# A transformer layer on eight cores: k regrouped in SBUF by GpSimd, attention's output in group order, another order of the seven products

### What is the reference?

```python
xn = _layernorm(x)                      # x: (2, 8192, 2048) float32
q, k, v = (xn @ W.T).reshape(B, S, 16, 128)        # for Wq, Wk, Wv
scores = jnp.einsum('bshd,bsgd->bshg', q, k) / math.sqrt(128)
attn = softmax(scores)                  # over the 16 heads g of the same token
s = jnp.einsum('bshg,bsgd->bshd', attn, v).reshape(B, S, E) @ Wo.T
x1 = xn @ quantize(w1).T                # w1, w2: (5632, 2048); quantize gives -1, 0, 1
x2 = xn @ quantize(w2).T
f = (sigmoid(x1) * x2) @ quantize(w3).T # w3: (2048, 5632)
return x + s * silu(f)
```

### What was edited?

- hs is gone. GpSimd copies each block of k into its room as `kg`, 16 groups of 128 contiguous elements, and the score matmuls read `kg`. The next block of k is loaded as soon as that copy is made, and the load of q is issued behind the copy.
- The tanh of a g step is made in place in `thb`, where `combine` now writes; the product with x2 is made in place in `cbh`, two buffers, and stored from there.
- Attention's output is written to `aob` with the 8 tokens of a group side by side, so that DRAM holds the tokens in group order; the epilogue's multiply reads `ss4` through a view that undoes it, and its factor 0.25 moves to the following addition.
- The seven products are made in another order; `snapshot` and `combine` follow it. The PSUM bank 0 is used by products 0 and 4 (before: 0 and 2), bank 2 by 2 and 5 (before: 3 and 5).

```diff
@@ -26,9 +26,9 @@
-LBLK = (0, 1, 4, 2, 5, 6, 3)
-RBLK = (0, 1, 5, 3, 6, 2, 4)
-PBANK = (0, 1, 0, 2, 3, 2, 4)
+LBLK = (0, 1, 2, 5, 4, 6, 3)
+RBLK = (0, 1, 3, 6, 5, 2, 4)
+PBANK = (0, 1, 2, 3, 0, 2, 4)
 AOSLOT = {4: 0, 6: 1, 5: 2, 3: 3, 2: 4, 1: 5, 0: 6}
@@ -176,12 +176,17 @@
             act[a + 8].append(("ao", i))
             if i % 4 == 3:
                 if i < 63:
-                    pool[a + 1].append(("qk", i // 4 + 1))
+                    pool[a + 1].append(("kg", i // 4 + 1))
+                    pool[a + 1].append(("ql", i // 4 + 1))
                     pool[a + 6].append(("vl", i // 4 + 1))
                 pool[a + 8].append(("aost", i // 4))
+            elif i % 4 == 1 and i < 60:
+                pool[a + 1].append(("kl", i // 4 + 1))
         self.att_end = A0 + SET_SLOTS * 63 + 8
-        pool[7 * self.gv0].append(("qk", 0))
+        pool[7 * self.gv0].append(("kl", 0))
+        pool[7 * self.gv0].append(("ql", 0))
         pool[7 * self.gv0].append(("vl", 0))
+        pool[7 * self.gv0 + 5].append(("kg", 0))
         i3 = (self.gam3_at - A0) // SET_SLOTS
         at = A0 + SET_SLOTS * i3 + 8
@@ -313,14 +318,14 @@
     NAB = 5
     ab = [atk(f"ab{i}", 112 + 8 * i, [128, 2048], F32) for i in range(NAB)]
-    hs = atk("hs", 112, [128, 4, 512], F16)
+    kg = atk("kg", 112, [128, 16, 128], BF16)
     thb = atk("thb", 116, [128, 8, 512], F16)
     lb2 = atk("lb2", 124, [128, 7, 1024], BF16)
...
     blk = {k: atk(f"blk{k}", 138 + 4 * i, [128, 128, 16], BF16) for i, k in enumerate("qkv")}
-    aob = atk("aob", 150, [128, 128, 16], BF16)
+    aob = atk("aob", 150, [128, 16, 128], BF16)
     TOP = 154
     sn = [atk(f"sn{i}", TOP + 2 * i, [128, 512], F32) for i in range(4)]
@@ -367,8 +372,9 @@
     s_cast, s_pv = sem("cast"), sem("pv")
     s_p, s_snap, s_cc = sem("p"), sem("snap"), sem("cc")
     s_cst = [sem(f"cst{i}") for i in range(2)]
-    s_th, s_hv, s_hst = sem("th"), sem("hv"), sem("hst")
-    s_ql, s_kl, s_vl = sem("ql"), sem("kl"), sem("vl")
+    s_th, s_hv = sem("th"), sem("hv")
+    s_hst = [sem(f"hst{i}") for i in range(2)]
+    s_ql, s_kl, s_vl, s_kg = sem("ql"), sem("kl"), sem("vl"), sem("kg")
     s_S, s_mx, s_ex, s_nm, s_T, s_tv, s_av, s_ao = (sem(x) for x in ("S", "mx", "ex", "nm", "T", "tv", "av", "ao"))
     s_aost, s_w3st = sem("aost"), sem("w3st")
     s_aol = [sem(f"aol{i}") for i in range(4)]
@@ -397,6 +403,7 @@
     for n_, (kd, *_r) in enumerate(subs):
         gsub_end[n_] = kidx[n_]
     THORD = (0, 1, 3, 2)
+    HSLOT = {0: 0, 2: 1, 3: 2, 1: 3}
     CCI = {0: 1, 1: 3, 3: 4, 2: 5}
     rs_done = {}
     c_ = 0
@@ -580,18 +587,29 @@
                     n = task[1]
                     _, j, s, _ = subs[n]
                     e.wait_ge(s_hv, 4 * kidx[n] + 4)
-                    e.dma_start(out=d_h[s, j], in_=hs[:]).then_inc(s_hst, 16)
-                elif what == "qk":
+                    e.dma_start(out=d_h[s, j], in_=cbh[n % 2][:]).then_inc(s_hst[kidx[n] % 2], 16)
+                elif what == "kl":
                     bl = task[1]
                     if bl == 0:
...
                         e.wait_ge(s_abd, pl.nab)
                     else:
+                        e.wait_ge(s_kg, bl)
+                    e.dma_start(out=blk["k"][:].rearrange("p (h i) r -> p h (i r)", i=8), in_=d_qkv["k"][:, :, bl * 128:(bl + 1) * 128].rearrange(
+                        "h p t -> p h t")).then_inc(s_kl, 16)
+                elif what == "kg":
+                    bl = task[1]
+                    e.wait_ge(s_kl, 16 * (bl + 1))
+                    if bl > 0:
                         e.wait_ge(s_S, 4 * bl)
-                    for k, sm in (("q", s_ql), ("k", s_kl)):
-                        e.dma_start(out=blk[k][:].rearrange("p (h i) r -> p h (i r)", i=8), in_=d_qkv[k][:, :, bl * 128:(bl + 1) * 128].rearrange(
-                            "h p t -> p h t")).then_inc(sm, 16)
+                    e.tensor_copy(out=kg[:], in_=blk["k"][:].rearrange("p c r -> p r c")).then_inc(s_kg, 1)
+                elif what == "ql":
+                    bl = task[1]
+                    if bl > 0:
+                        e.wait_ge(s_S, 4 * bl)
+                    e.dma_start(out=blk["q"][:].rearrange("p (h i) r -> p h (i r)", i=8), in_=d_qkv["q"][:, :, bl * 128:(bl + 1) * 128].rearrange(
+                        "h p t -> p h t")).then_inc(s_ql, 16)
                 elif what == "vl":
                     bl = task[1]
                     if bl > 0:
@@ -602,7 +620,7 @@
                     bl = task[1]
                     e.wait_ge(s_ao, 4 * bl + 4)
                     e.dma_start(out=d_ao[:, :, bl * 128:(bl + 1) * 128].rearrange("h p t -> p h t"),
-                                in_=aob[:].rearrange("p (h i) r -> p h (i r)", i=8)).then_inc(s_aost, 16)
+                                in_=aob[:]).then_inc(s_aost, 16)
                 elif what == "w3st":
                     pi = task[1]
                     j, c = preps[pi][1]
@@ -627,7 +645,8 @@
                                 ).then_inc(s_aol[r], 16)
                 elif what == "rl":
                     s, p = task[1], task[2]
-                    e.wait_ge(s_hst, 16 * 44)
+                    for i in range(2):
+                        e.wait_ge(s_hst[i], 16 * 22)
                     if p in LATE_AFTER:
                         e.wait_ge(s_p, 7 * (pl.d0[s] - 1) + LATE_AFTER[p] + 1)
                     else:
@@ -667,17 +686,17 @@
             m = 7 * n + pos
             if pos == 0 and n > 0:
-                e.wait_ge(s_snap, 3 * n - 1)
+                e.wait_ge(s_snap, 3 * n)
             elif pos == 1 and n > 0:
                 e.wait_ge(s_cc, 5 * n - 4)
-            elif pos == 2:
+            elif pos == 2 and n > 0:
+                e.wait_ge(s_cc, 5 * n - 2)
+            elif pos == 3 and n > 0:
+                e.wait_ge(s_cc, 5 * n - 3)
+            elif pos == 4:
                 e.wait_ge(s_snap, 3 * n + 1)
-            elif pos == 3 and n > 0:
-                e.wait_ge(s_cc, 5 * n - 2)
-            elif pos == 4 and n > 0:
-                e.wait_ge(s_cc, 5 * n - 3)
             elif pos == 5:
-                e.wait_ge(s_snap, 3 * n + 3)
+                e.wait_ge(s_snap, 3 * n + 2)
             elif pos == 6 and n > 0:
                 e.wait_ge(s_cc, 5 * n)
             if kind == "d":
@@ -702,6 +721,8 @@
                         e.wait_ge(s_nd, 2 * NDVEP * (k + 1))
                         e.wait_ge(s_np, 2 * NPOOLP * (k + 1))
                     if pos == 2:
+                        e.wait_ge(s_ts, 4 * s + 2)
+                    if pos == 4:
                         e.wait_ge(s_ts, 4 * s + 3)
                     if pos == 6:
                         e.wait_ge(s_ts, 4 * s + 4)
@@ -709,6 +730,8 @@
                 if pos < 2:
                     e.wait_ge(s_aol[pos], 16 * (s + 1))
                 if pos == 2:
+                    e.wait_ge(s_ats, 4 * s + 2)
+                if pos == 4:
                     e.wait_ge(s_ats, 4 * s + 3)
                 if pos == 6:
                     e.wait_ge(s_ats, 4 * s + 4)
@@ -726,7 +749,7 @@
                     rt = xr[:, s, RBLK[pos], i, :]
                 end = q == len(order) - 1
                 m_ = e.matmul(out=bank[PBANK[pos]][:], lhsT=lt, rhs=rt,
-                              start=(q == 0 and pos not in (2, 5)), stop=end, skip_group_check=True)
+                              start=(q == 0 and pos not in (4, 5)), stop=end, skip_group_check=True)
             m_.then_inc(s_p, 1)
         e.wait_ge(s_const, 80)
@@ -752,7 +775,7 @@
                     bl = i // 4
                     if i % 4 == 0:
                         e.wait_ge(s_ql, 16 * (bl + 1))
-                        e.wait_ge(s_kl, 16 * (bl + 1))
+                        e.wait_ge(s_kg, bl + 1)
                     if i > 0:
                         e.wait_ge(s_ex, i)
                     e.matmul(out=bank[5][:], lhsT=mkl[:], rhs=mkr[:].unsqueeze(1).broadcast_to([32, 4, 128]),
@@ -760,7 +783,7 @@
                     for g in range(4):
                         r = 4 * (i % 4) + g
                         m_ = e.matmul(out=bank[5][:, g * 128:(g + 1) * 128], lhsT=blk["q"][:, :, r],
-                                      rhs=blk["k"][:, :, r], start=False, stop=True, skip_group_check=True)
+                                      rhs=kg[:, r, :], start=False, stop=True, skip_group_check=True)
                     m_.then_inc(s_S, 1)
                 elif what == "T":
                     i = task[1]
@@ -883,34 +906,45 @@
         def combine(n, pos):
             kind, j, s, ui = subs[n]
-            out = cd if kind == "d" else (cbb[n % 2] if kind in "qkvo" else cbh[n % 2])
+            if kind == "g":
+                out = thb[:, 4 * s:4 * s + 4, :]
+            elif kind == "u":
+                out = cbh[n % 2]
+            else:
+                out = cd if kind == "d" else cbb[n % 2]
+            oc = [HSLOT[c] for c in range(4)] if kind in "gu" else range(4)
             if pos == 1:
```

(78 more changed lines are left out.)

### What does the profiler show before the change?

The page is one execution under the profiler, slowest core; times in us unless marked ns, Lnnn a source line. Parts: engine busy times, 40 slices in busy tenths (PEclk is TensorE's granted clock), DMA queues, the critical chain, the costliest instruction groups (busy, mean ns, idle before and its releaser), DMA issues.

```text
span 3007.3 us, 38681 instructions; the slowest of 8 cores (2979.8 to 3007.3 us)
## 1 busy us (share of the span) xinstructions
PE 2639.0 (88%) x12196; PEld 1185.2 (39%) x12196; DVE 1543.6 (51%) x2216; ACT 1318.5 (44%) x1862; POOL 338.4 (11%) x398
## 2 busy tenths in 40 slices
PE   4678999999988999998899989989678998578998
PEld 1223444444444444444344444434233443233443
DVE  5764444444544455565565666555563333563333
ACT  4324655655566666655566655655220111220111
POOL 4320111111000000001011011110100000100000
PEclk7789999999999999999899999999899999799999
DMA  8438999997666666557567677766645543745542
GB/s 142 98 118 268 327 321 325 321 327 244 194 200 206 202 221 219 182 164 206 165 196 201 187 198 207 211 176 190 224 149 187 173 151 126 254 151 190 172 152 96
DMA packets 161654, 604.29 MB, mean 201 GB/s; under 512 B 14896, under 2 KB 52912, under 8 KB 123568
## 3 DMA queue, kind: packets, MB, share of 16 engines
q1 hardware_dynamic: 92048, 434.82, 44.4%
q0 software_dynamic: 69408, 167.01, 20.2%
HBM read 508.18 MB, written 101.97 MB: 203 GB/s over the span
## 4 chain that ended last, share of the span: by engine, by line
PE 61%; DMA 14%; issue 11%; DVE 10%; ACT 3%; POOL 1%; DVEq 0%; SPq 0%; ACTq 0%; POOLq 0%
PE bank L728 57%; DMA wf<-wo 3%; DMA wf<-wq 2%; PE bank L762 2%; DMA d_h<-hs 2%; DMA wf<-wk 2%; DVE lb L882 1%; DMA wf<-wv 1%; DVE lb L853 1%; DMA rh<-d_h 1%; DMA blkk<-d_k 1%; ACT ab L1143 1%; DMA aop<-d_ao 1%; DVE tt L988 1%; PE bank L788 1%
## 5 line engine op out<-in xcount | busy, mean ns | idle before, releaser
L728 PE MATMUL bank<-xr,lb 128*128 128x512 f16 x7616 | 1728.4, 386 | 93.0 <-DVE lb L882 34.5
L728 PEld LDWEIGHTS bank<-xr,lb 128*128 128x128 bf16 x7616 | 749.2, 100 | 1004.5 <-issue 174.5
L728 PE MATMUL bank<-rh,l 128*128 128x512 f16 x2464 | 539.4, 382 | 23.3 <-DMA rh<-d_h 23.3
L1108 ACT COPY sn<-bank 128x512 f32<-128x512 f32 x168 | 98.8, 588 | 690.6 <-PE bank L728 690.3
L902 DVE TENSOR_TENSOR sn<-sn,bank 128x512 f32<-128x512 f32 x168 | 115.2, 686 | 505.8 <-PE bank L728 502.4
L728 PEld LDWEIGHTS bank<-rh,l 128*128 128x128 fp8e4 x2464 | 241.6, 98 | 320.8 <-issue 34.4
L728 PE MATMUL bank<-aop,lb 128*128 128x512 bf16 x896 | 215.4, 402 | 101.3 <-DVE lb L882 48.9
L1113 ACT COPY sn<-bank 128x512 f32<-128x512 f32 x168 | 98.8, 588 | 275.5 <-PE bank L728 274.9
L728 PEld LDWEIGHTS bank<-aop,lb 128*128 128x128 bf16 x896 | 89.6, 102 | 227.0 <-issue 138.0
L1100 ACT ACTIVATE lbi<-wf,sml 128x2048 int16<-128x2048 f32 x88 | 177.5, 2017 | 0.0
L1118 ACT COPY sn<-bank 128x512 f32<-128x512 f32 x168 | 101.7, 605 | 160.5 <-PE bank L728 160.3
(11 more groups left out here) (93 smaller groups left out, 2181.6 us busy)
## 6 DMA issues: line engine op xcount, KB each, us to landing
wf<-w SPq DMA_DIRECT2D x152, 1024.0 KB, 6.3
ab<-w SPq DMA_DIRECT2D x88, 1024.0 KB, 12.8
l<-d_w3p SPq DMA_DIRECT2D x112, 352.0 KB, 4.5
wf<-wo SPq DMA_DIRECT2D x32, 1024.0 KB, 8.0
wf<-wq SPq DMA_DIRECT2D x24, 1024.0 KB, 9.8
wf<-w SPq DMA_DIRECT2D x32, 768.0 KB, 5.9
d_h<-hs POOLq DMA_DIRECT2D x44, 512.0 KB, 3.9
rh<-d_h POOLq DMA_DIRECT2D x22, 1024.0 KB, 13.4
```

The costliest lines, as they stand in the source:

```text
L728: m_ = e.matmul(out=bank[PBANK[pos]][:], lhsT=lt, rhs=rt, start=(q == 0 and pos not in (2, 5)), stop=end, skip_group_check=True)
L1108: e.copy(out=sn[0][:], in_=bank[0][:]).then_inc(s_snap, 1)
```

### How fast was the old version?

| | |
|---|---|
| time, median of 3 runs | 3032.32 us (3021.53 to 3094.66) |
| span of the profiled execution | 3007.3 us, slowest of 8 cores (2979.8 to 3007.3) |
| TensorE busy | 2639.0 us (88%) |
| VectorE, ScalarE, GpSimd busy | 1543.6, 1318.5, 338.4 us |
| matmuls of the q, k, v, g, u steps | 7616, 386 ns each |
| chain that ended last | PE 61%, DMA 14%, issue 11%, DVE 10%, ACT 3% |

### Faster or slower?

The kernel now needs 3.3% less time.

| | before | after |
|---|---|---|
| time, median | 3030.89 us (5 runs, the three of above among them) | 2928.02 us |
| ratio, 95% interval | | 0.9669 [0.9629, 0.9709] |
| span of the profiled execution | 3007.3 us | 2926.5 us |
| TensorE busy in it | 2639.0 us | 2594.6 us |
| VectorE, ScalarE, GpSimd busy | 1543.6, 1318.5, 338.4 us | 1609.2, 1208.9, 403.7 us |

The kernel is 3.3% faster, 100 us of 3031. Some executions of every kernel, here one of five before and two of five after, take some per cent longer (as a rule with one die at a lower granted clock), and the ratios leave them out. The profiled executions differ by 80.8 us: 44.4 us are busy time of TensorE, 36.4 us idle time.

What follows compares the result with a forecast made beforehand. The prediction took TensorE to bound the kernel, busy 2639 us of 3007. Its terms, 47 + 55 + 25 - 10 - 7 = 110 us gained, gave 2922 us, range 2880 to 2980.

Steps and rivals of the forecast that it cites:

- Scores, 47 us forecast: 256 score products on TensorE: with k contiguous, they go from 73.7 us busy to the transposes' pace, 47 us less.
- The price of GpSimd's copy, 7 us forecast: GpSimd's sixteen copies of k, about 4.6 us each, well ahead of use; may hold VectorE up a little: 7 us.
- the forecast's slow case: GpSimd copies strided k at about 18 us each, q's load late, VectorE stalls: about 3070 us; chance of slower 0.04.
- The order, 55 us less 10 forecast: Seven products: more slack per PSUM copy takes 55 us off waits of 53.8 and 19.5; combines' burst adds some 10.
- the burst of three combines: After the sixth product, three combines (2.1 us) come in one burst: some 10 us of new waits.
- The store and aob, together 25 us forecast: Store off VectorE's path, aob output in runs of eight: 25 us off TensorE's 80.5 us of waits for tt.
- The epilogue: Strided multiply of the epilogue: should cost nothing that shows.

### Why the total came out as forecast, though two of its terms did not

The forecast was 2922 us and the measured time 2928.02: 100 us gained, 110 forecast. The main cause of the gain is that the attention stage, where TensorE alternates with VectorE and ScalarE in every set, shrank from 1257 to 1163 us; the other stages together grew by 4 us. Two parts carry most of it. The score matmuls' contiguous k took 43.8 us off TensorE's busy time, and with k strided again (and no copy) the kernel was 36 us slower. The second buffer for the product with x2 took VectorE's wait for a store off the path, and with that wait put back the kernel was 30 us slower. That the sum came within 6 us of the measured time is in part luck: the order of the products was put at 45 us net and gave 17 to 25, the store and the output's layout were put at 25 and gave 40 to 48. Waits below are TensorE's, and "median core" is the median of the eight cores.

- **Scores, 47 us forecast.** The group went from 73.7 to 29.9 us, 424 to 240 ns a matmul. The comparison with the transposes, which had an equally strided stationary operand and a contiguous moving one, gave the size: the moving operand's stride was nearly the whole cost. Right. The Trainium skill's page "SBUF — State Buffer", section "Door 1: The DMA port swizzle", says that SBUF is read at full bandwidth only with consecutive accesses in the same 16 bytes. k's elements were 32 bytes apart, and this trace agrees: 422 ns in the median against 226.
- **The price of GpSimd's copy, 7 us forecast, 4.6 us a copy.** A copy took 3.98 us, well under the 18 us of the forecast's slow case. The 16 copies cost VectorE 34 us of busy time in the attention stage (767 us on the median core, 733 without them), more than the forecast's "a little". What TensorE felt of it was not isolated. Without the copy, and with strided scores, its waits for VectorE's tt and eb (the copied transposes and the softmax weights) were 22 us shorter on the median core, 41 against 62, but slower scores shorten these waits too. The forecast also left a gain out, k's early load: without it the median core waited 12 us for k, with it 4 us for the first copy. The net of scores, copy and load is the 36 us measured, against 40 forecast.
- **The order, 55 us less 10 forecast. This step was mis-sized.** Put alone into the kernel before it gave 25 us (12 to 37); taken out of the changed kernel it cost 17 us. The waits for ScalarE's copies did fall, from 74 to 29 us on the median core with the order alone, but the waits for the weights' sums rose from 80 to 124 us. That wait, 83.4 us on the slowest core, was the largest of the kernel before and did not enter the forecast, which kept a quarter of the copies' waits back for the weights' transfers. That TensorE gets to the end of a unit of weights earlier and meets sums which wait for their transfers is likely (in the first stage VectorE itself waited 105 us for transfers of weights on the median core before and 107 after), but not shown by a run of its own. With the order taken out of the changed kernel, 13 to 15 us of these two kinds of waits came back on the same chip. The 12 us that the order alone won by the stages' medians are in the attention stage. That the burst of three combines costs 10 us was not isolated; the waits for eb rose from 9 to 14 us on the median core with the order alone, and by 1 us in the changed kernel.
- **The store and aob, together 25 us forecast by shorter waits for tt. Mis-sized too, the other way.** The waits for tt fell by half, from 84 to 42 us on the median core. With the store's wait put back they were 61 us and the kernel 30 us slower, so the store is nearly half of this fall. With the slow copy to aob put back they stayed at 41 us, and the kernel was 10 to 18 us slower, while the waits for eb rose from 20 to 25 us and those for ScalarE's copies in attention from 6 to 8: aob did not act by the wait that the forecast named. What made the other half of the fall is open. The forecast took a third of the wait for tt, where VectorE's wait for the store alone was 82.0 us (the 83.1 that it names are all idle time before that instruction).
- **The epilogue.** Its strided multiply went from 692 to 1086 ns, 25 us of VectorE's time in all, and the stage where it stands took 959 us before and 952 after. Off the path, as said.

The single effects, 36, 30, 17 to 25 and 10 to 18 us, sum to 93 to 109 us, where the kernel gained 100. No large interaction shows, but each effect is uncertain by 10 us or more. The q, k, v stage is 11 us longer after the change, of which 4.2 are the first wait for GpSimd's copy and some 4 came with the order alone (789 us against 785); the rest was not traced to a part, and cores differ there by up to 18 us in one execution.

### What carries over to other kernels?

Compare two groups that differ in one operand's layout: where equally many matmuls of equal size differ in time, the layout is the price, and nearly all of it is saved on the engine that sets the end (here 43.8 us of busy time gave 36). A wait removed on that engine is only worth what the next wait does not take back; ask of each stage what it waits for next, and expect most of the gain in the stage whose limit is the removed wait. When a short transfer holds an engine long, split the wait in two: the time until it is issued, as it may stand behind other transfers in its engine's program, and the time from there until it lands, as it shares the DMA engines with them.

### What did the runs show of the hardware?

**VectorE stops until the end of GpSimd's copy, in some of its instructions.** Timeline of the changed kernel (start us, us, engine, line and operation, in brackets the idle time before and what ended it):

```profile
928.96 4.29 POOL L606 COPY kg<-blkk 128x2048 bf16<-128x2048 bf16 x1 [34.18 <-PE bank L785]
929.42 4.38 DVE L1029 SCALAR_TENSOR_TENSOR cbh<-thb,cbh 128x512 f16<-128x512 f16 x1
```

The product with x2 normally takes 0.69 us; begun in the copy, it ended 0.55 us after it. In the same way the scaling of 4 elements, 0.17 us, took up to 4.34 us. The combines' additions that read PSUM are exempt: one ran inside another copy of 3.90 us, and none of these 504 took over 0.69 us. The Trainium skill's page "SBUF — State Buffer", section "SBUF: two separate sides", calls the port pair that GpSimd and VectorE share an exclusive lock, held by whoever starts first for a whole instruction; of VectorE's it names those in a 2-port mode and, against a GpSimd instruction that reads SBUF, those with two inputs in SBUF. The trace agrees: the product with x2 has two inputs in SBUF and took 4.38 us in place of 0.69.

**A wait costs clock too.** In the kernel before a wait of VectorE for a store of the hidden product held TensorE for 7.9 us, from 941.6 to 949.5. In windows of 4 us (the window, its length, the busy us of TensorE, its weight load, VectorE, ScalarE and GpSimd with their instructions, the granted clock, the DMA share and GB/s):

```profile
937.00:941.00 4.00, 4.00 (x26) 2.08 (x24) 0.05 (x1) 2.31 (x4) 1.74 (x2) 1.00 0.84 294
941.00:945.00 4.00, 0.62 (x3) 0.10 (x1) 0.00 (x0) 0.00 (x0) 0.00 (x0) 0.94 1.04 300
945.00:949.00 4.00, 0.00 (x0) 0.00 (x0) 1.61 (x3) 0.00 (x0) 1.16 (x1) 0.50 0.76 260
949.00:953.00 4.00, 3.47 (x12) 1.54 (x13) 2.08 (x4) 2.32 (x1) 0.00 (x0) 0.50 0.40 108
953.00:957.00 4.00, 4.00 (x15) 1.62 (x14) 1.89 (x3) 0.98 (x2) 1.74 (x2) 0.78 0.49 111
957.00:961.00 4.00, 4.00 (x20) 1.79 (x19) 1.46 (x3) 1.63 (x2) 0.00 (x0) 1.00 0.78 238
```

The granted clock was 1.00 before the stop, 0.50 (1.2 of 2.4 GHz) in it and for the first 4 us after, 0.78 in the next, so that 27 matmuls ran in 8 us where 20 ran in the 4 us behind. The runs show what this is worth. In the attention stage the large matmuls took 1033 us on the median core before, 1032 with the new order alone and 1031 with the store's wait put back into the changed kernel; in these three TensorE's longest waits for VectorE's copy of the transposes were 10 to 12 us. In the changed kernel, where the longest is 3.4 us, they took 1025. The other kernels without such long waits took 1020 to 1027, save one that waited for GpSimd's copy instead, up to 11.3 us: 1046. So some 5 of the 30 us that the store's wait costs are clock. The Trainium skill's page "TensorE: Matmul & The Clock Gate", section "What's actually happening", says that an idle spell puts the array back to half its clock and that activity releases it. This trace agrees, with 0.50 after the stop and 1.00 some 8 us later.
